# First cross attention of a two-layer network: 128-token tiles that run across batches, masking by a product, scores read where they were made

### What does this kernel compute?

```python
def _L0_xattn_ref(x_text, x_vision, text_mask, vision_mask, Wq, Wk, Wv, W_film_in, ...):
    Q = (x_text @ Wq).reshape(Bb, Tt, H, DH)
    K = (x_vision @ Wk).reshape(Bb, Gg, H, DH)
    scores = jnp.einsum('bthd,bghd->bhtg', Q, K) / np.sqrt(DH).astype(np.float32)
    scores = jnp.where(vision_mask[:, None, None, :], scores, -jnp.inf)
    topv, topi = jax.lax.top_k(scores, K_TOP)
    probs = jax.nn.softmax(topv, axis=-1)
    ...
    attn = jnp.zeros_like(scores).at[bi, hi, ti, topi].set(probs)
    attn_mean = attn.mean(axis=1)
    c_t = jnp.einsum('btg,bgd->btd', attn_mean, x_vision @ Wv)
    c_t = c_t * text_mask[..., None]
    x = layernorm(x_text, g_norm_in, b_norm_in)
    scale_in, shift_in = jnp.split(c_t @ W_film_in + b_film_in, 2, axis=-1)
    x = x * (1.0 + mod_gate * scale_in) + mod_gate * shift_in
    y = s4d(x, log_dt, A_re, A_im, C_re, C_im, D_skip)
    ...
def _L1_xattn_ref(x, context, mask, W_q, W_k, W_v, W_o, b_o):
    ...
    k = (context @ W_k).reshape(b, j, HEADS, DIM_HEAD)
    v = (context @ W_v).reshape(b, j, HEADS, DIM_HEAD)
```

### Which lines change?

The 1792 tokens are cut into 14 tiles of 128 that run across batches, so that the top-32 search runs in 28 pairs (`NPA`) and not in 32. The mask is no longer added by GpSimd: TensorE adds it in PSUM by a product of a constant 1/32 with the mask, in bf16, over the 32 rows of each head. VectorE and ScalarE read the scores straight from PSUM, so the copy is dropped; each pair uses the same four PSUM banks, and the next pair's scores wait until the first replacement and the exponential of the pair before have read them. A tile across two batches has its products cut by batch, 22 parts in all for 14 tiles. Two whole batches (0 and 4) of the third layer's keys and values are made in the first stage (`early`), the other six in the second by a fixed table of slots. The work of a batch behind its search is laid out in slots (`BACK`, `PRE`) that are written out in full, with no loop register. The text mask and the 1/4 for the heads move into the copy of the film product. Loads of the first stage are reordered: the constants of the convolution are started by ScalarE, the weight `wk1` and a context come first on SyncE, and `X` later.

```diff
@@ sizes and schedule
-TK = 12
+TK = 11
+NE = 3
+TILES = B * S // 128
+NPA = 2 * TILES
...
-        def picked(b, u, s):
-
-            return b * (U0 * TK) + (2 * TK * (u // 2) + 2 * s + u % 2 + 1)
+        def picked(p, a, s):
+
+            return p * (2 * TK) + (2 * s + a + 1)
...
+        def tile_parts(i):
+
+            o = []
+            for b in range(B):
+                lo, hi = max(128 * i, S * b), min(128 * i + 128, S * b + S)
+                at = lo
+                while at < hi:
+                    p0 = at - 128 * i
+                    n = 32 if p0 % 64 and hi - at > 32 else hi - at
+                    o.append((b, at - S * b, n, p0))
+                    at += n
+            return o
...
+        PRE = [None, 0, 4, 8, 12, 14, 18, 22]
+        BACK = [4, 8, 12, 15, 19, 23, 26, 29]
+        SLOTS = BACK[B - 1] + 5
+
+        KV_EARLY = (0, 4)
+        KV_SLOTS = {1: {0: 4, 1: 4, 2: 3, 3: 3}, 2: {4: 1, 5: 1, 6: 6, 7: 6}, 3: {8: 1, 9: 1, 10: 6, 11: 6},
+                    5: {14: 2, 15: 2, 16: 2, 17: 8}, 6: {19: 5, 20: 2, 21: 7}, 7: {22: 1, 23: 3, 24: 1, 25: 6, 26: 1, 27: 2}}
...
+        def p_order():
+            o = [("KV", 0, i) for i in range(8)] + [("film", n) for n in range(12)] + [("KV", 0, i) for i in range(8, 14)]
+            return o + [("KV", KV_EARLY[1], i) for i in range(14)]
+        P_ORDER = {n: i for i, n in enumerate(p_order())}
...
@@ sync
+            sp.dma_start(wk1p, rows_of(io["L1_xattn_W_k"])).then_inc(l_kvp[0], 16)
...
+            sp.dma_start(wv1p, rows_of(io["L1_xattn_W_v"])).then_inc(l_kvp[1], 16)
+            early_context(1)
+            for i in range(4):
+                sp.dma_start(X[:, 4 * i:4 * i + 4, :], Xd[:, 4 * i:4 * i + 4, :]).then_inc(l_x[i], 16)
...
+            for c, (b, i) in enumerate(P_KV):
+                sp.wait_ge(p_emptied, P_ORDER["KV", b, i] + 1)
+                sp.dma_start(kv_home(b, i), kv_rows(kvp[c % 2], i)).then_inc(l_kvs[c % 2], 16)
...
@@ GpSimd
-            def mask_scores(b, u):
-                pool.wait_ge(maskb_ready, b + 1)
-                pool.wait_ge(s_emptied, b * U0 + (u + 1))
-                s = Sc[:, u % 2, :]
-                pool.tensor_tensor(s, s, maskb, ALU.add).then_inc(s_masked, 1)
...
+            def add_head(u):
+
+                i, h = divmod(u, H0)
                 if h:
-                    pool.wait_ge(scaled, b * U0 + (u + 1))
-                    n = 3 * t + h
+                    pool.wait_ge(scaled, u + 1)
                     if h > 1:
-                        pool.wait_ge(summed, b * 6 + (n - 1))
-                    pool.tensor_tensor(A[:, t, :], A[:, t, :], E[:, u % 2, :], ALU.add).then_inc(summed, 1)
+                        pool.wait_ge(summed, 3 * i + (h - 1))
+                    pool.tensor_tensor(A[:, i % 2, :], A[:, i % 2, :], E[:, u % NE, :], ALU.add).then_inc(summed, 1)
 
             def film_piece(b, t):
...
@@ ScalarE
-            def empty_scores(b, u):
-                act.wait_ge(s_full, b * U0 + (u + 1))
-                if not (isinstance(b, int) and b * U0 + u < 2):
-                    act.wait_ge(topk, picked(b, u - 2, 2))
-                    act.wait_ge(exp_done, b * U0 + (u - 1))
-                act.activation(Sc[:, u % 2, :].rearrange("p (a g) -> p a g", a=2),
-                               psum[0:TP, 2 * (u % 2):2 * (u % 2) + 2, 0:GH], ACT.Copy).then_inc(s_emptied, 1)
...
+            def exp(u):
+                p, a = divmod(u, 2)
+                act.wait_ge(topk, picked(p, a, 2))
+                if u >= NE:
+                    act.wait_ge(scaled, u - NE + 1)
+                    i, h = divmod(u - NE, H0)
+                    if h:
+                        act.wait_ge(summed, 3 * i + h)
+                act.activation(E[:, u % NE, :].rearrange("p (g m) -> p g m", g=2), psum[:, 2 * a:2 * a + 2, 0:GH], ACT.Exp,
+                               bias=negm[:, u % 8:u % 8 + 1]).then_inc(exp_done, 1)
...
+            def scale(u):
+                p, a = divmod(u, 2)
+                i, h = divmod(u, H0)
+                act.wait_ge(topk, picked(p, a, TK - 1))
+                if h == 0 and i > 1:
+                    act.wait_ge(g_full, a_at("AT", i - 2, 1))
+                e = E[:, u % NE, :]
+                act.activation(e if h else A[:, i % 2, :], e, ACT.Copy, scale=rsum[:, u % 8:u % 8 + 1]).then_inc(scaled, 1)
...
@@ TensorE
+            def early(b, i):
+                n = P_ORDER["KV", b, i]
+                if n >= 4:
+                    pe.wait_ge(p_emptied, n - 3)
+                ctx = cxTp[KV_EARLY.index(b)]
+                for k in range(KV):
+                    if i < 8:
+                        m, h = divmod(i, 2)
+                        mm = pe.matmul(psum[:, n % 4, 0:GH], wk1p[:, k, m * 128:(m + 1) * 128],
+                                       ctx[:, k, h * GH:(h + 1) * GH], start=k == 0, stop=k == KV - 1)
+                    else:
+                        mm = pe.matmul(psum[0:GP, n % 4, :], ctx[:, k, (i - 8) * GP:(i - 7) * GP], wv1p[:, k, :],
+                                       start=k == 0, stop=k == KV - 1)
...
-            def scores(b, u, ready=None):
-                t, h = divmod(u, H0)
-                if ready is not None:
-                    pe.wait_ge(g_emptied, ready)
-                if not (isinstance(b, int) and b * U0 + u < 2):
-                    pe.wait_ge(s_emptied, b * U0 + (u - 1))
-                rows = slice(32 * h, 32 * h + 32)
+            def scores(p):
+                i, h0 = p // 2, 2 * (p % 2)
+                if p:
+                    pe.wait_ge(topk, picked(p - 1, 1, 2))
+                    pe.wait_ge(exp_done, 2 * p)
+                pe.wait_ge(g_emptied, a_at("q", tile_batches(i)[-1], 0))
+                pe.wait_ge(maskb_ready, tile_batches(i)[-1] + 1)
                 for g in range(2):
-                    mm = pe.matmul(psum[0:TP, 2 * (u % 2) + g, 0:GH], qT[rows, t * TP:(t + 1) * TP],
-                                   kT[rows, g * GH:(g + 1) * GH], start=True, stop=True)
+                    cols = slice(g * GH, (g + 1) * GH)
+                    for b, q0, n, p0 in tile_parts(i):
+                        for a in range(2):
+                            rows = slice(32 * (h0 + a), 32 * (h0 + a) + 32)
+                            pe.matmul(psum[p0:p0 + n, 2 * a + g, 0:GH], qT[b % 2][rows, q0:q0 + n],
+                                      kT[b % 2][rows, cols], start=True, stop=False)
+                        for a in range(2):
+                            rows = slice(32 * (h0 + a), 32 * (h0 + a) + 32)
+                            mm = pe.matmul(psum[p0:p0 + n, 2 * a + g, 0:GH], onesb[rows, 0:n],
+                                           maskb[b % 2][rows, cols], start=False, stop=True)
                 mm.then_inc(s_full, 1)
...
+            pre(0)
+            pe.wait_ge(half_set, 3)
+            scores(0)
+            pe.wait_ge(l_kvw, 32)
+            for s in range(SLOTS):
+                if s + 1 < NPA:
+                    scores(s + 1)
+                if not late_pre(s):
+                    for b in in_slot(PRE, s):
+                        pre(b)
+                for b in stage(s, 1):
+                    film_piece(b)
+                for b, i in kv_groups(s):
+                    kv(b, i)
+                for b in stage(s, 2):
+                    dft_piece(b)
+                for b in stage(s, 3):
+                    inv_piece(b)
+                for i in tile_in(s):
+                    turned_tile(i)
+                for b in stage(s, 0):
+                    means(b)
+                if late_pre(s):
+                    for b in in_slot(PRE, s):
+                        pre(b)
...
@@ VectorE
-            def pick(b, j, between):
-
+            def pick(p, between):
 
                 for s in range(9):
-                    for i in range(2):
-                        u = 2 * j + i
+                    for a in range(2):
+                        u = 2 * p + a
                         if s == 0:
-                            dve.wait_ge(s_masked, b * U0 + (u + 1))
+                            dve.wait_ge(s_full, p + 1)
                         else:
-                            dve.wait_ge(topk, picked(b, u, s - 1))
-                        dve.sem_inc(on["dve"], 1)
-                        m = m8[:, i, :]
+                            dve.wait_ge(topk, picked(p, a, s - 1))
+                        m, sc, s2 = m8[:, a, :], psum[:, 2 * a:2 * a + 2, 0:GH], S2[:, a, :]
                         if s == 0:
-                            ins = V.max(m, Sc[:, i, :])
+                            ins = V.max(m, sc)
                         elif s == 1:
-                            ins = V.tensor_scalar(negm[:, u:u + 1], m[:, 0:1], -1.0, None, ALU.mult)
+                            ins = V.tensor_scalar(negm[:, u % 8:u % 8 + 1], m[:, 0:1], -1.0, None, ALU.mult)
                         elif s == 2:
-                            ins = V.match_replace(S2[:, i, :], m, Sc[:, i, :], TAKEN)
```

(227 more changed lines are left out.)

500 lines of the change are left out of this document (172 added, 328 removed).

### What does the profiler show before the change?

How to read it: one execution, slowest core, us unless ns; L and a number is a source line. 1 busy time by engine, 2 the same in 40 slices (tenths; PEclk the granted TensorE clock), 3 DMA queues, 4 the chain that set the end, 5 groups by cost and what they waited for, 6 DMA issues and landing times.

```text
span 3015.4 us, 34760 instructions
## 1 busy us (share of the span) xinstructions
PE 2581.1 (86%) x10980; PEld 1528.2 (51%) x10980; DVE 1555.6 (52%) x3291; ACT 1003.1 (33%) x2036; POOL 659.4 (22%) x544
## 2 busy tenths in 40 slices
PE   5288898998886799999789999999998889989676
PEld 2244454544442344444266766676655656656333
DVE  7969888888988201101222322322230667766565
ACT  1034444444443221111034533454231333333442
POOL 0023554465356401201300000000000131110003
PEclk9588999999997899999879999999998899999798
DMA  5022111111111400000200000000001322210001
GB/s 166 0 80 83 51 44 58 50 59 42 68 50 66 142 0 10 13 3 9 100 21 1 1 0 0 0 0 0 0 14 57 108 81 79 87 60 1 1 1 49
DMA packets 49551, 124.57 MB, mean 41 GB/s; under 512 B 4688, under 2 KB 15568, under 8 KB 46384
## 3 DMA queue, kind: packets, MB, share of 16 engines
q1 hardware_dynamic: 49432, 123.15, 12.1%
HBM read 94.89 MB, written 28.25 MB: 41 GB/s over the span
## 4 chain that ended last, share of the span: by engine, by line
PE 64%; DVE 14%; issue 12%; DMA 3%; ACT 3%; POOL 2%; SPq 1%; DVEq 0%; ACTq 0%; POOLq 0%
PE psum L1652 7%; PE psum L1773 7%; PE psum L1762 7%; PE psum L1639 6%; PE psum L1560 5%; PE psum L1693 3%; PE psum L1844 3%; PE psum L1534 2%; PE psum L1869 2%; PE psum L1551 2%; PE psum L1702 2%; PE psum L1912 2%; PE psum L1820 2%; PE psum L1854 2%; PE psum L1902 2%
## 5 line engine op out<-in xcount | busy, mean ns | idle before, releaser
L1039 ACT ACTIVATE arena<-psum 112x512 f32<-112x512 f32 (+5 forms) x320 | 160.3, 532 | 398.8 <-PE psum L1560 108.9
L1652 PE MATMUL psum<-arena 128*112 128x512 f32 x512 | 224.3, 599 | 0.7 <-ACT arena L1198 0.7
L1773 PE MATMUL psum<-arena 128*112 128x512 f32 x512 | 222.3, 592 | 0.6 <-ACT arena L1223 0.6
L2246 DVE TENSOR_TENSOR arena<-psum,X 112x512 f32<-112x512 f32 x16 | 11.1, 692 | 378.6 <-PE psum L1652 378.6
L1762 PE MATMUL psum<-arena 128*128 128x224 f32 x1024 | 204.4, 359 | 0.0
L1762 PEld LDWEIGHTS psum<-arena 128*128 128x128 f32 x1024 | 193.8, 192 | 8.7 <-issue 6.1
L1639 PE MATMUL psum<-arena 128*128 128x448 f32 x512 | 195.1, 543 | 0.8 <-ACT arena L1190 0.8
L2405 DVE CUSTOM_DVE_ANT_0 arena<-psum,arena 112x750 f32<-112x750 f32 x128 | 114.9, 935 | 144.7 <-PE psum L1844 143.5
L1365 ACT ACTIVATE arena<-arena 112x750 f32<-112x750 f32 x128 | 116.8, 914 | 196.9 <-DVE arena L2405 196.9
L2167 DVE MATCH_REPLACE8 arena<-arena 112x750 f32<-112x750 f32 x192 | 176.0, 924 | 0.0
L1223 ACT ACTIVATE arena<-psum 128x224 f32<-128x224 f32 (+3 forms) x192 | 76.6, 423 | 297.0 <-PE psum L1748 134.6
(11 more groups left out here) (265 smaller groups left out, 4710.2 us busy)
## 6 DMA issues: line engine op xcount, KB each, us to landing
keys<-arena SPq DMA_DIRECT2D x32, 375.0 KB
values<-arena SPq DMA_DIRECT2D x48, 250.0 KB
arena<-keys SPq DMA_DIRECT2D x8, 1500.0 KB, 7.2
arena<-values SPq DMA_DIRECT2D x8, 1500.0 KB
arena<-in_ctxT SPq DMA_DIRECT2D x8, 1125.0 KB, 8.4
arena<-in_ctx SPq DMA_DIRECT2D x8, 1125.0 KB
arena<-in_L_xattn_W SPq DMA_DIRECT2D x1, 4096.0 KB, 12.3
arena<-in_L_ffn_up_wT SPq DMA_DIRECT2D x1, 4096.0 KB, 12.4
```

What stands on the lines that cost most here:

```text
L1039: act.activation(dst, s if src is None else src(s), ACT.Copy, scale=scale).then_inc(g_emptied, 1)
L1652: mm = pe.matmul(psum[0:TP, 4 + t % 2, :], gT[:, k, t * TP:(t + 1) * TP], w2[:, k, :], start=k == 0, stop=k == KH - 1)
L1773: mm = pe.matmul(psum[0:TP, bank, :], gTb[:, k, t * TP:(t + 1) * TP], wd0[:, k, :], start=k == 0, stop=k == KH - 1)
```

### How fast was the old version?

| | |
|---|---|
| median of 3 runs | 3012.14 us |
| the profiled execution's own time | 3017.22 us |
| its span | 3015.4 us, at a mean granted TensorE clock of 0.929 |
| TensorE busy | 2581.1 us (86%) |
| VectorE busy | 1555.6 us (52%) |
| ScalarE busy | 1003.1 us (33%) |
| GpSimd busy | 659.4 us (22%) |

### What was expected?

It took TensorE to become the second stage's bound: 40 us from fuller windows, 13 us less load and about 10 us at the start, less some for the tail, gave about 60 us: 2950 us, 2895 to 2992 in 8 of 10.

### What happened to the run time?

New time over old: 1.0264, so slower.

The kernel became slower: 3090.38 us (median of 4 runs, 3085.32 to 3103.99) against 3012.18 us (4 runs, 3011.68 to 3014.08), a ratio of 1.0264 with a 95% interval of 1.0238 to 1.0291. The profiled execution took 3092.16 us, with a span of 3090.4 us at a mean granted clock of 0.912 (0.929 before).

A forecast was written before the change was run, and what follows sets the result against it.

The forecast's parts named there:

- without the hop through ScalarE and GpSimd it should wait less: Second stage, VectorE: with scores no longer passing through those two engines it waits less; no size of its own given.
- 40 us from fuller TensorE windows: Second stage's searches, some 770 us: TensorE goes from near 88% busy to 93%, so the same work takes about 40 us less.
- 16.57 us: Second stage, VectorE: the time a pair of searches takes from start to start.
- the 66 us: Second stage, VectorE: what four pairs of searches fewer save, at 16.57 us a pair.
- 64 us off for values and keys: Second stage, TensorE: a quarter of the values and keys leaves for the first stage, (128.0 + 127.2) / 4 = 64 us.
- 51 us on for more score and mask products: Second stage, TensorE: 352 score records instead of 256 add 18 us, 176 mask products add 33 us.
- The rival: Second stage, TensorE: score and mask products no longer overlap, 262 us instead of 49, about 3100 us; slower at all: 0.10.
- nearly hidden there: First stage: VectorE is full and TensorE busy 20.6 of 50 us, so nearly all moved values and keys are hidden.
- some 10 us gained at the start: Start of the kernel: a shorter start gives about 10 us.
- The tail: Behind the last search: film and transform of the last two batches follow it, a longer tail costing "some", no size given.
- TensorE, not VectorE, sets this stage: Second stage: with fewer pairs VectorE's work no longer sets it; TensorE's load falls only about 13 us and becomes the bound.

### Why was the prediction wrong?

The prediction was 2950 us, 60 us faster, and the kernel took 3090.38 us against 3012.18 us.

**The main cause is a wait that the change put at the head of TensorE's work.** The scores of a pair are read straight from their four PSUM banks, so the next pair's score products must wait until the exponential has read them. ScalarE does that exponential behind the evictions of TensorE's slot before, and TensorE's program begins each slot with the score products. The two engines take turns: TensorE stood idle 129 us ahead of the score products (0.4 us before the change), in 27 gaps of 3.7 to 13.0 us, and each gap left it at half clock (0.50 in the products right behind one, 0.83 over the search, 0.93 before). With ScalarE's copy to a second buffer put back and the rest as changed, the kernel took 2922.52 us, 168 us less, with that idle at 9.7 us and the clock at 0.95: 79 us of the gain are idle time of TensorE in the search, 86 us the same products at a higher clock. With no second buffer, but the score products moved from the head to the end of the slot, it took 2941.23 us.

**The step that failed** is "without the hop through ScalarE and GpSimd it should wait less", said of VectorE, and with it the sum's largest term, 40 us from fuller TensorE windows. The prediction took the copy for a hop on VectorE's path and put nothing into the sum for what dropping it does to TensorE. It was the second buffer, which let TensorE run a pair ahead. VectorE did lose work (519 us busy in the search instead of 658) but it stood idle 268 us instead of 98, and TensorE's share of busy time in the search fell from 88% to 83% instead of rising to 93%. With the copy put back it rose to 91%, and the kernel was 90 us faster than before the change, where the sum had 60.

**The pace of the searches.** The prediction read 16.57 us as what a pair of searches takes. That was the shortest of 31 intervals, and the mean was 24.3 us; the 66 us that it derived from it did not enter its sum.

**TensorE's load.** The sum took 64 us off for values and keys and put 51 us on for more score and mask products. The 64 us were right: with the copy put back, so without the gaps, values and keys take 191 us instead of 255 us. The 51 us were too much: score and mask products then keep TensorE busy for 68.9 us, with stretches in which both run counted once, against 48.8 us for the scores before, 20 us more. In the changed kernel they take 118.8 us, 70 us more; what is above the 20 is the lower clock behind the gaps.

**The rival.** The strongest way to be slower, products that no longer overlap, gave about 3100 us, close to the time measured, but by the wrong mechanism. It wanted 262 us for these products, and they keep TensorE busy for 118.8 us, much of it at the low clock; with the mask products left out the kernel still took 3064.76 us. That its time came close was luck.

**The first stage.** The prediction had the keys and values that move to the first stage nearly hidden there, and some 10 us gained at the start; the first search came 20 us later. That TensorE has idle time in a stretch does not say that the work can be put in at any place in it. Here eight key groups stood ahead of the folded weight and hung on a store that SyncE issued behind all its loads, at 40 us. With the folded weight first the first search starts at 180.9 us, 10 us sooner than before the change, and the kernel took 3064.82 us: the size was right for that order.

**The tail** was named, but only as "some". It grew by 35 us. By the trace, tiles across batches leave the last but one batch's film and transforms to the end: the means of the last batch began 71.7 us behind the start of the last search, where it had been 32.3 us. No run tested that alone.

**Right** was what it took for granted, that a search itself would not become dearer (1.77 us for two, 1.78 us before), and its step that TensorE, not VectorE, sets this stage once the pairs are fewer: with the scores at the end of the slot VectorE waits 139 us for them and the kernel is still 71 us faster than the 3012.18 us of before.

### What carries over to other kernels?

A copy out of PSUM that looks like a detour may be the second buffer that lets the producer run ahead; before it is dropped, find what then frees the banks, and where that reader stands in its own engine's program. A wait at the head of an engine's loop body is paid in every turn; the same wait behind the body's other work can be free. When TensorE is the bound, price a new gap twice, as idle time and as slower products behind it: here 79 us and 86 us.

### What was not expected of the hardware?

The loss by the clock was as large as the loss by waiting: some 655 us of TensorE's busy time in the search shrank to 569 us for the same products when the gaps of 3.7 to 13 us went. A score record took 805 ns behind the gaps and 502 ns without them. The Trainium skill, on the page "TensorE: Matmul & The Clock Gate", section "HAM oscillation — how this bites in real kernels", reports that double-buffering PSUM gave no further gain in a kernel whose loop had already been put in an order that keeps TensorE busy; here a second buffer is what kept it busy, and gave 168 us.

The last part of the span, behind the stage that was changed, became 11.5 us shorter. It is as long with the copy put back (1959.4 us), so the waits in the search have no part in it. What caused it is open.
